# A graph attention layer: the high products as one matmul of 512 columns

### What is the reference?

```python
h = x @ W.T                                   # x 4096 x 256, W 256 x 256
src = h @ a1; dst = h @ a2
e = leaky_relu(src[:, None] + dst[None, :], 0.2)
e = where(adj == 0, -9e15, e)                 # adj 4096 x 4096, int32
attention = softmax(e, axis=1)
out = layernorm(x + attention @ h)            # over 256, eps 1e-5
```

### Which lines change?

The two parts of h are interleaved block by block in one tensor, so that a block's `h_hi` and `h_lo` stand next to each other as 512 columns. The two high products of a block become one matmul of 512 columns into a whole PSUM bank: the left half of the bank collects high x `h_hi` and, as before, low x `h_hi`; the right half collects high x `h_lo`. ScalarE scales both halves into a two-part `y`, and GpSimd adds the parts ahead of its addition of x. For the last three tiles VectorE adds the second half in a second operation. The ring of `y` goes from four to three, and the ring of reloaded x rows as well.

```diff
-    NY = 4
+    NY = 3
+    NX = 3
...
-        h_hi = sb("h_hi", [P, NT, F], fp16)
-        h_lo = sb("h_lo", [P, NT, F], fp16)
+        h_parts = sb("h_parts", [P, NT, 2, F], fp16)
+        h_hi = h_parts[:, :, 0, :]
+        h_lo = h_parts[:, :, 1, :]
...
-        xr = sb("xr", [P, NO, F], fp32)
+        xr = sb("xr", [P, NX, F], fp32)
...
-        y = sb("y", [P, NY, F], fp32)
+        y_parts = sb("y_parts", [P, NY, 2, F], fp32)
+        y = y_parts[:, :, 0, :]
+        y_low = y_parts[:, :, 1, :]
...
-                if n >= NO:
-                    sp.wait_ge(y_done, RELOADED[n - NO] + 1)
-                sp.dma_start(xr[:, n % NO, :], x_v[:, t, :]).then_inc(xr_in[n % NO], 16)
+                if n >= NX:
+                    sp.wait_ge(y_done, RELOADED[n - NX] + 1)
+                sp.dma_start(xr[:, n % NX, :], x_v[:, t, :]).then_inc(xr_in[n % NX], 16)
...
                 wait_for_x(pool, t)
+                nc.gpsimd.tensor_tensor(y[:, r, :], y[:, r, :], y_low[:, r, :], ALU.add).then_inc(joined, 1)
+                pool.wait_ge(joined, t + 1)
                 nc.gpsimd.tensor_tensor(y[:, r, :], y[:, r, :], x_rows(t), ALU.add).then_inc(y_done, 1)
...
-                nc.scalar.activation(y[:, t % NY, :], acc[t % NA][:, 0:F], ACT.Copy, scale=rden[:, t % 4:t % 4 + 1]
+                nc.scalar.activation(y_parts[:, t % NY, :, :], acc[t % NA].rearrange("p (b f) -> p b f", b=2), ACT.Copy, scale=rden[:, t % 4:t % 4 + 1]
...
                     out=y[:, r, :], in0=acc[t % NA][:, 0:F], scalar=rden[:, t % 4:t % 4 + 1], in1=x_rows(t),
+                    op0=ALU.mult, op1=ALU.add).then_inc(joined, 1)
+                dve.wait_ge(joined, t + 1)
+                nc.vector.scalar_tensor_tensor(
+                    out=y[:, r, :], in0=acc[t % NA][:, F:2 * F], scalar=rden[:, t % 4:t % 4 + 1], in1=y[:, r, :],
                     op0=ALU.mult, op1=ALU.add).then_inc(y_done, 1)
...
                 sums = acc[t % NA][:, 0:F]
+                both_sums = acc[t % NA]
...
-                        nc.tensor.matmul(sums, hiT[:, j, :], h_hi[:, j, :], start=(j == 0), stop=False)
-                        nc.tensor.matmul(sums, hiT[:, j, :], h_lo[:, j, :], start=False, stop=False)
+                        nc.tensor.matmul(both_sums, hiT[:, j, :], h_parts[:, j, :, :].rearrange("p b f -> p (b f)"),
+                                         start=(j == 0), stop=False)
```

More of the change, by code:

```diff
@@ L146, in gat_layer @@
         sq_dve = e32[:, 2, :].rearrange("p (g t f) -> p g t f", t=HG, f=F)
-        sq_act = h_lo[:].rearrange("p t f -> p (t f)").bitcast(fp32).rearrange("p (g t f) -> p g t f", t=HG, f=F)
+        sq_act = h_parts[:, 0:NT // 2].rearrange("p t b f -> p (t b f)").bitcast(fp32).rearrange("p (g t f) -> p g t f", t=HG, f=F)
         nmax = sb("nmax", [P, NS], fp32)
@@ L161, in x_rows @@
                 return x_kept[:, KEPT.index(t), :]
-            return xr[:, RELOADED.index(t) % NO, :]
-        y = sb("y", [P, NY, F], fp32)
+            return xr[:, RELOADED.index(t) % NX, :]
+        y_parts = sb("y_parts", [P, NY, 2, F], fp32)
+        y = y_parts[:, :, 0, :]
+        y_low = y_parts[:, :, 1, :]
         stats = sb("stats", [P, 2, 6], fp32)
@@ L232, in gat_layer @@
         rden_done = sem("rden_done")
-        xr_in = [sem(f"xr_in{r}") for r in range(NO)]
+        xr_in = [sem(f"xr_in{r}") for r in range(NX)]
         x_kept_in = sem("x_kept_in")
@@ L240, in wait_for_x @@
                 n = RELOADED.index(t)
-                engine.wait_ge(xr_in[n % NO], 16 * (n // NO + 1))
+                engine.wait_ge(xr_in[n % NX], 16 * (n // NX + 1))
         scaled_done = sem("scaled_done")
+        joined = sem("joined")
         y_done = sem("y_done")
```

### Where does the old version spend its time?

One profiled execution on the slowest core, in us unless ns is written; L12 is line 12 of the kernel. 1 busy time (PEld: TensorE's weight loads), 2 busy tenths in 40 slices (PEclk: granted clock), 3 DMA queues, 4 the chain that ended last, 5 costly groups with the idle time before them and its releaser, 6 DMA issues. The chain is left out here.

```text
span 445.1 us, 9244 instructions
## 1 busy us (share of the span) xinstructions
PE 431.7 (97%) x3772; PEld 388.7 (87%) x3772; DVE 411.6 (92%) x420; ACT 405.9 (91%) x327; POOL 269.7 (61%) x163
## 2 busy tenths in 40 slices
PE   6999999899999999999999999999999999999995
PEld 5888898789999999999999999999999999988884
DVE  4999999999999999999999899999999999999761
ACT  3959989999999999999999999999999999999930
POOL 0000131457777777777777577677776666699860
PEclk9999999999999999999999999999999999999999
DMA  7993789999999999999999999999999999999995
GB/s 239 400 419 130 130 263 299 295 275 286 263 280 264 249 283 271 289 304 270 280 304 275 277 263 258 290 271 277 267 277 285 284 287 275 288 195 198 205 190 138
DMA packets 166650, 117.84 MB, mean 265 GB/s; under 512 B 149840, under 2 KB 162512, under 8 KB 162512
## 3 DMA queue, kind: packets, MB, share of 16 engines
q1 hardware_dynamic: 166064, 117.26, 99.6%
q10 hardware_dynamic: 544, 0.00, 0.1%
HBM read 75.83 MB, written 4.19 MB: 180 GB/s over the span
## 5 line engine op out<-in xcount | busy, mean ns | idle before, releaser
L343 POOL TENSOR_SCALAR dsum<-den,sigma 128x1 f32<-128x1 f32 x32 | 58.7, 1835 | 132.2 <-ACT e L452 132.2
L587 DVE CUSTOM_DVE_ANT_0 e<-mask,nd_row 128x4096 f32<-128x4096 bf16 x30 | 132.7, 4422 | 0.1
L846 PE MATMUL ps<-h_hi,eT 128*128 128x256 f16 x568 | 125.7, 273 | 2.6 <-DMA eT<-rows 2.1
L847 PE MATMUL ps<-h_lo,eT 128*128 128x256 f16 x568 | 125.7, 272 | 0.0
L864 PE MATMUL ps<-h_hi,eT 128*128 128x256 f16 x456 | 124.3, 273 | 0.0
L866 PE MATMUL ps<-h_hi,eT 128*128 128x256 f16 x456 | 124.3, 273 | 0.0
L865 PE MATMUL ps<-h_lo,eT 128*128 128x256 f16 x456 | 124.3, 273 | 0.0
L358 POOL TENSOR_TENSOR rstd<-veps,powers 128x1 f32<-128x1 f32 x32 | 115.3, 3602 | 10.9 <-DVE veps L634 10.6
L452 ACT ACTIVATE e<-e,ebias 128x4096 f32<-128x4096 f32 x32 | 118.8, 3714 | 2.5
L444 ACT ACTIVATE e<-e,s_col 128x4096 f32<-128x4096 f32 x32 | 118.4, 3702 | 0.0
L614 DVE TENSOR_TENSOR rows<-e,rows 128x2048 f16<-128x2048 f32 (+1 forms) x32 | 72.4, 2262 | 1.3 <-ACT rows L470 1.1
(11 more groups left out here) (79 smaller groups left out, 439.3 us busy)
## 6 DMA issues: line engine op xcount, KB each, us to landing
e<-in_adj_dram SPq DMA_DIRECT2D x32, 2048.0 KB, 8.8
eT<-in_x_dram SPq DMA_DIRECT2D x8, 512.0 KB, 8.7
out_dram<-o_sb SPq DMA_DIRECT2D x32, 128.0 KB, 7.8
xr<-in_x_dram SPq DMA_DIRECT2D x24, 128.0 KB, 8.4
eT<-rows SPq DMA_TRANSPOSE x64, 4.9
early<-in_x_dram SPq DMA_DIRECT2D x1, 1024.0 KB, 10.3
early<-in_L_gnn_W_dram SPq DMA_DIRECT2D x1, 256.0 KB, 3.1
ident<-in_identity_dram SPq DMA_DIRECT2D x1, 64.0 KB, 2.9
```

The lines of the kernel that those rows point to most:

```text
L587: nc.vector.tensor_tensor_reduce(out=e32[:, t % NS, :], in0=mask[:], in1=nd_row[:], scale=1.0, scalar=3e38, op0=ALU.add, op1=ALU.min, accu ...
L846: nc.tensor.matmul(sums, hiT[:, j, :], h_hi[:, j, :], start=(j == 0), stop=False)
L847: nc.tensor.matmul(sums, hiT[:, j, :], h_lo[:, j, :], start=False, stop=False)
```

### How fast was the old version?

| | |
|---|---|
| median of 3 runs | 447.32 us (446.43 to 447.36) |
| the profiled execution's own time | 446.85 us |
| its span | 445.1 us |
| TensorE matmul (PE) busy | 431.7 us, 97% |
| TensorE weight load (PEld) busy | 388.7 us, 87% |
| VectorE (DVE) busy | 411.6 us, 92% |
| ScalarE (ACT) busy | 405.9 us, 91% |
| GpSimd (POOL) busy | 269.7 us, 61% |
| granted TensorE clock | 0.998 |

### What was expected?

The prediction took TensorE and ScalarE as both full at about 12 us a tile. 447.3 + 2 (ScalarE early) + 0.3 (ScalarE late) + 0.5 (VectorE at the end) - 0.3 (TensorE) = 449.8 us, between 446.0 and 453.5.

### Did it help?

Run time went up by 2.1%.

The changed kernel takes 456.65 us, the median of 4 runs (455.91 to 457.17), against 447.34 us for the kernel before beside it: a ratio of 1.0206 (95% interval 1.0185 to 1.0227), slower by 9.3 us. The profiled execution has a span of 454.5 us, where it was 445.1.

The account below looks back on a forecast made before the run.

Parts of the forecast that it names:

- the one on GpSimd: GpSimd's extra add per tile: some 0.9 us, off the path because GpSimd is busy in only 30 of 40 us.
- The steps on ScalarE: Scaling 512 instead of 256 columns: +0.18 us in each of 29 tiles; about 2 us lands early, 0.3 us late.
- The 0.1 us of room: ScalarE's spare time per tile in the first half, leaving 0.15 us a tile to land over about 13 tiles.
- The room late: ScalarE's spare time per late tile, roughly 0.3 us, taking most of its extra work; about 0.3 us lands.
- The step on TensorE: Fewer matmul instructions: perhaps 1 ns x 32 x 31 tiles, up to 1 us back where ScalarE doesn't hold the pace.
- the strongest way to the other side: TensorE alone sets the pace, 2 to 3 ns per instruction: saves 2 to 3 us, 445.3 us; chance of faster 0.2.
- The step on the shorter rings: The shorter rings are free: a y slot is read out most of a tile before its next writer.
- The end of the kernel: VectorE makes two additions instead of one, 482 ns each; one for the last tile is on the path: +0.5 us.

### Why was the prediction wrong?

The direction was right: slower. The size was not, 449.8 us (446.0 to 453.5) against 456.65. The step that failed is the one on GpSimd: the prediction held that its extra addition, about 0.9 us a tile, was off the path, because GpSimd was busy in only 30 of 40 us.

- **The main cause of the measured outcome is GpSimd's extra addition.** With the changed kernel's scaling put back to 256 columns and the addition kept, the kernel took 455.59 us, 11.2 us more than with the wide matmul and the shorter rings alone (444.38 us; about 0.5 us of the difference is VectorE's second operation in the last tile), and the period of a tile was 12.35 us, that of the changed kernel, where the kernel before had 11.92 early and 12.22 late. With the addition alone taken out it took 449.78 us, and the period was 12.13 us. GpSimd's idle time lay elsewhere in the tile. Its power operation doesn't end while VectorE makes a tile's low part and the next mask (4.38 us there, 0.55 us at the end of the kernel, where VectorE is idle). What follows, a normalisation of 1.24 us and the additions, has to fit under VectorE's 2.3 us of work on the flipped pieces, the 1024-column pieces of a tile that TensorE transposes and VectorE reads from PSUM. One addition of 0.73 us fits. Two end 0.35 to 0.57 us into the masking (VectorE's next step, which adds the mask to the scores), which then takes 0.21 to 0.43 us longer than its 4.42 us. The masking's result is what ScalarE needs for its next tile, and VectorE's next mask starts 2.9 us behind it, so the loop closes: 5.18 us from the mask's start to the end of the additions, 4.28 to the end of the masking, 2.9 to the next mask.
- The changed kernel's first tiles show the same. Its period is 12.13 us for two tiles, as long as GpSimd has no normalisation to do ahead of the additions, and 12.34 to 12.36 us from then on, but for the tile with three flipped pieces and the last three.
- That an overlap on VectorE and GpSimd is behind the longer masking is read from the times, since no semaphore is between them: with the wide scaling and without it, the masking is longer by the overlap less 0.14 us (0.35 us of overlap: 4.42 to 4.63 us; 0.57: 4.42 to 4.85). The Trainium skill, "SBUF — State Buffer", sections "Who interferes with whom" and "SBUF: two separate sides", states that a VectorE instruction with two SBUF inputs contends with a GpSimd instruction that reads SBUF, and that whichever starts first holds the shared ports for its whole instruction. The trace agrees: the masking reads the mask and a row from SBUF and got 0.43 us longer behind an addition that had 0.57 us to go, while the work on the flipped pieces, with one input from PSUM, took 2.35 us with GpSimd's three operations beside it and 2.36 us before with two.
- The steps on ScalarE: the prediction put its extra work at 0.18 us a tile, and from start to start it is 0.22 (0.35 to 0.57). With GpSimd's addition taken out it landed on ScalarE's period whole early and late, not "almost whole" early and hardly at all late. The 0.1 us of room read from 39.6 busy us of 40 wasn't there: ScalarE waited for nobody in those tiles, and the early period rose by 0.21 us. The room late existed only as long as TensorE set the pace, and the wide matmul made TensorE faster. In the changed kernel itself this cost hides behind GpSimd's loop: taking the wide scaling away left the ratio to the kernel before at 1.019, where the whole change has 1.021.
- The prediction let a delay on ScalarE count almost whole early, as if ScalarE set the pace there. It didn't: TensorE was busy for 319.95 of the 320 us from 80 to 400 us in the kernel before, and its product of a tile began 17.8 us after the tile's leaky_relu in the fifth tile and 22.3 us after it from the 21st to the 28th. ScalarE's 11.92 us built up a lead over TensorE's 12.22, and TensorE set the time early as well as late; by these numbers a slower ScalarE first uses up that lead. In the changed kernel TensorE was busy for 316.18 us of that stretch, and 12.35 us a tile is more than its 12.14 (32 blocks of 0.3247 us and 1.75 us of transposes).
- The step on TensorE, that a small overhead per instruction gives back up to 1 us and about 0.3 in the sum, had the right mechanism and too small a size. The wide matmul and the shorter rings, without the work behind them, took 444.38 us, 3.2 us saved. A block of 512 and 256 columns takes 2.6 ns less than one of three matmuls; times 32 blocks and 32 tiles that is 2.7 us, and the spans of the profiled executions differ by 2.8 (445.1 and 442.3). It is what the prediction named as the strongest way to the other side (TensorE alone sets the pace, and 2 to 3 ns of each matmul are a cost per instruction: 445.3 us). The Trainium skill, "TensorE: Matmul & The Clock Gate", section "Wait — 56ns, not 53.3ns?", states a fixed cost of about 2.5 ns per matmul at the 2.4 GHz clock. The trace agrees with 2.6 ns for one matmul fewer a block, at a granted clock of 1.00.
- The step on the shorter rings, taken as free, held in the kernel with the wide matmul and the rings alone: no cost shows there. In the changed kernel ScalarE's last scaling waited 0.53 us for GpSimd's normalisation of the tile three before it, whose slot a ring of four would not have needed; TensorE's last product but one waited for that scaling, and what this cost in the end isn't shown.

```profile
426.97 0.69 ACT L495 ACTIVATE y_parts<-ps,rden 128x512 f32<-128x512 f32 x1 [0.53 <-POOL o_sb L375]
```

- The end of the kernel was put at +0.5 us for one more addition on VectorE, and that held: from the last tile's first addition to the end it is 5.2 us where it was 4.8. But from the last leaky_relu to the end it grew by 1.1 us. The rest, about 0.6 us, lies before that addition, with TensorE's last products, and was not in the prediction. In the changed kernel the last but one of them waited for the late scaling. In the kernel without GpSimd's addition, in which this part grew by 0.5 us against the kernel with the wide matmul and the rings alone, it waited for a transposing DMA. Why that landed later is not shown.

That the kernel without GpSimd's addition took just the 449.8 us of the prediction is chance in its terms: ScalarE's part was larger than forecast, and so was TensorE's gain.

### What carries over to other kernels?

An engine's idle share says little about room for one more operation; look where in the tile its idle time lies, and what the operation will run beside. GpSimd's normalisation and additions moved here in the stretch in which VectorE read from PSUM, so that stretch, less what is already in it, was the room: 2.3 us less 2.0. And when two costs show in a tile, test each without the other before adding them up: here either alone gave a period of its own, 12.13 us with the longer scaling and 12.35 us with GpSimd's addition, and the kernel with both ran at the longer one.

### What did the runs show that was not expected?

Making GpSimd's second addition overlap more with VectorE's masking did not lengthen the loop: the masking ended 4.28 us after that addition in the changed kernel and in the one with the scaling put back, whether it had begun 0.35 or 0.57 us ahead of the addition's end. And GpSimd's power operation of one column, 0.55 us when VectorE is idle, took 4.38 us in steady state: in a tile of the changed kernel it ended at 165.91 us, and VectorE's mask, which reads a single tensor, at 165.87.
